# Sixteen-head attention on 32-row tiles of PE, with one copy of the keys

## The chip, the cores and the metric

The kernel runs on all 8 cores of one Trainium2 chip. Each core computes one of the 8 batch entries (512 tokens of width 128) with the same program and no exchange. The metric is the device time in microseconds of the slowest core. The engines are named as in the profile: PE (TensorE, its matrix products), PEld (its weight loads), DVE (VectorE), ACT (ScalarE), POOL (GpSimd), SP (SyncE, which issues transfers).

## The reference

Six stages, each on the layer norm of the running `x` and added to it: `ffn0` (4 experts of 512, top 2 of a router with a hidden layer), `att0`, `ffn0` again, `ffn1` (16 experts of 256), `att1` (one head), `ffn1` again. The change is in `att0`, causal attention with 16 heads of 8 dimensions:

```python
q = (x @ Wq.T).reshape(B, T, H, Dh).transpose(0, 2, 1, 3)   # H = 16, Dh = 8, T = 512
k = (x @ Wk.T).reshape(B, T, H, Dh).transpose(0, 2, 1, 3)
v = (x @ Wv.T).reshape(B, T, H, Dh).transpose(0, 2, 1, 3)
logits = jnp.einsum('bhqd,bhkd->bhqk', q, k) * Dh ** -0.5
logits = jnp.where(causal_mask, -finfo.max, logits)          # strictly upper triangle
attn = softmax(logits); out = einsum('bhqk,bhkd->bhqd', attn, v) ...
return out @ Wo.T
```

## The kernel before

**Heads and groups.** Each head has 32 rows (`ROWS`): for q its high part, its low part, its high part again, then minus the largest logit in two parts; for k high, high, low, then ones. One product over these 32 rows gives the logit with its rounding corrected (and shifted). Four heads fill the 128 partitions, so there are 4 groups (`GROUPS`, `GH` = 4 heads each). `q_rows` and `k_rows` hold tokens on partitions; `queries(g)` and `keys(g)` (L649, L662) transpose a group into PSUM and it is copied to `qT` and `kT`.

**Masked copies of k.** A product over all 128 partitions would add up four heads. So `kT` holds 16 slots of 128 x 512, one per head, in which the rows of the other three heads are zero. For groups 0 and 1 ACT makes the four copies with `scale=m.heads[:, h:h+1]` (L806). For groups 2 and 3 ACT copies the bank to `xTh` or `xTl` (L809) and POOL multiplies it by the columns of `heads` (L960), counted by `kt_pool`.

**First pass.** For each group six items (`FIRST`): query tiles 3, 2, then 1 and 0, for two pairs of heads. PE writes each head's logits into a bank of its own, rows of queries on partitions (L683; 512 columns for tile 3, 384 for tile 2, twice 256 for tiles 1 and 0), then adds the causal mask by a bf16 product with `ident_b` (L689). DVE takes the largest of each row (L886). There are two pairs of banks: item u waits for the reduction of item u-2. After six items DVE writes the maxima into `q_rows` (L896, L898), and `shift(g)` transposes them (L697) into `qTm`.

**Second pass.** Twelve units per group, over key tiles `TILES_OF = ((0,), (1, 3), (2,))` and four heads each: PE makes the shifted logits with keys on partitions (L718; 512, 384 and 128, or 256 columns), ACT takes the exponential into `pT` (L829), and POOL zeroes what lies above the diagonal (L969). In the last group, units 4 to 11, PE adds the mask instead (L721, after each L718). Two banks for groups 0 to 2, four for the last. `values(g, j)` (L739) multiplies by `v` with the head's 32 output columns, four heads on four groups of 32 PSUM partitions; `gather` copies that out and `average` transposes it (L751) and divides.

**Order.** `att0_items()` writes out one order for all engines: the second pass of group g-1 is woven between the first-pass items of group g, with `shift`, `values`, `gather`, `average` and the transposes of groups 2 and 3 at fixed places. PE keeps this order strictly. At the end come short runs of idle products (L137) and the output projection.

Of the kernel before, what the change touches and what calls it, by code (L numbers as in the profile page):

```python
# [17 lines left out]
F32R = mybir.dt.float32r  # L18
BF16 = mybir.dt.bfloat16
ALU = mybir.AluOpType  # L20
ACT = mybir.ActivationFunctionType
AX = mybir.AxisListType

P = 128
D = 128
CORES, S = 8, 512
# [5 lines left out]
def f32(ap):  # L32
    return ap.bitcast(F32)
# [30 lines left out]
NORM_SIGNALS = "stats rstd xn turned xh xl "  # L64
# [450 lines left out]
def ffn_pool(g, m, w, sig, run, beside):  # L515
# [8 lines left out]
    for e in range(1, E - plan.ending + 1):  # L524
        g.wait_ge(sig["scaled"], run * (E - 1) + e + 1)
        if e > 1:
# [9 lines left out]
GH = HEADS // GROUPS  # L536
# [12 lines left out]
SHIFT_AT = 1  # L549
AFTER_UNIT = {7: ("values", 0, 0), 10: ("values", 0, 1), 11: ("values", 0, 3)}  # L550
AFTER_NEXT = {2: ("values", 1, 2), 3: ("gather", 1), 6: ("average", 1)}
ATT0_SIGNALS = (NORM_SIGNALS + "vstep qkv k_hi rows v_copied q_turned k_turned qt kt k_raw kt_pool logit largest max_hi qmax qmt qtm shifted exped masked "
                "ready pv pv_out pvt recip o o_turned oh ol proj added")


def att0_items():


    items = [("turn",)] + [("project", j) for j in range(CH)]
    items += [("queries", 0), ("keys", 0), ("queries", 1), ("keys", 1)]  # L560
    seconds, passed = [(g, u) for g in range(GROUPS) for u in range(NU)], 0

    def second(until):
        nonlocal passed
        for g, u in seconds[passed:until]:
            items.append(("second", g, u))
            for table in (AFTER_NEXT, AFTER_UNIT):
                if u in table and g >= table[u][1]:
                    what, back, *tile_no = table[u]
                    items.append((what, g - back, *tile_no))  # L570
        passed = max(passed, until)

    cols = [sum(i + 1 for i in tiles) for tiles, _ in FIRST]
    for g in range(GROUPS):
        done = 0
        for a in range(NA):
            items.append(("first", g, a))
            done += cols[a]
            if a == NA - 1:
                items.append(("largest", g))  # L580
            if g == 0 and a in ROWS_AT:
                items.append(ROWS_AT[a])
            target = NU * (g - 1 + done / sum(cols)) - LEFT
            if g > 0 and a == SHIFT_AT:
                items.append(("shift", g - 1))
            second(max(0, int(min(target, NU * (g if a > SHIFT_AT else g - 1)))))
    items.append(("shift", GROUPS - 1))
    second(len(seconds))
    last = GROUPS - 1
    return items + [("values", last, VALUE_TILES[-1]), ("gather", last), ("average", last), ("output",)]  # L590


def units_before(j):
# [19 lines left out]
def att0_tensor(t, m, w, sig):  # L613
# [3 lines left out]
    def take_misc(signal, value):  # L617

        if misc_free:
            t.wait_ge(*misc_free.pop())  # L620
        misc_free.append((signal, value))
# [29 lines left out]

    def keys(g):

        if g == 1:
            take_misc(sig["kt"], 2 * GH)
        if g == 2:
            t.wait_ge(sig["kt"], GH)
        if g == 3:
            take_misc(sig["k_raw"], 2)
        _, k_bank = row_banks(m, g)  # L660
        for j in range(CH):
            ins = t.transpose(tile(k_bank, j), m.k_rows[:, j, g * P:(g + 1) * P], m.ident[:, :])  # L662
        ins.then_inc(sig["k_turned"], 1)

    def first_pass(g, a):

        (tiles, pair), u = FIRST[a], g * NA + a
        if a == 0:
            t.wait_ge(sig["qt"], g + 1)
        if u < 2:  # L670

            t.wait_ge(sig["v_copied"], 2 * (u + 1))
        if u >= 2:
            t.wait_ge(sig["largest"], u - 1)
        outs = [ring[2 * (u % 2) + k] for k in range(2)]
        for k in range(2):
            if a < 2:

                t.wait_ge(sig["kt" if g < 2 else "kt_pool"], (g % 2) * GH + 2 * pair + k + 1)
            at = 0  # L680
            for i in tiles:
                wide = max((i + 1) * P, 2 * P)
                t.matmul(outs[k][:, at:at + wide], m.qT[:, g, i * P:(i + 1) * P], m.kT[:, g * GH + 2 * pair + k, 0:wide],  # L683
                         start=at == 0, stop=False, skip_group_check=True)
                at += wide

        first, n = tiles[0] * P, len(tiles) * P
        for k in range(2):
            ins = t.matmul(outs[k][:, first:first + n], m.ident_b[:, :], m.mask_b[:, 0:n], start=False, stop=True, skip_group_check=True)  # L689
        ins.then_inc(sig["logit"], 1)  # L690
# [9 lines left out]
    def second_pass(g, u):  # L700

        k = g * NU + u
        if u == 0:
            t.wait_ge(sig["qtm"], g + 1)
        if k == 0:

            t.wait_ge(sig["qt"], 3)
            t.wait_ge(sig["k_raw"], 1)
        if g < GROUPS - 1 and k >= 2:
            t.wait_ge(sig["exped"], k - 1)  # L710
        if g == GROUPS - 1 and u < RING0:
            t.wait_ge(sig["largest"], GROUPS * NA)
        if g == GROUPS - 1 and u >= RING0:
            t.wait_ge(sig["exped"], k - RING0 + 1)
        (h, js), at, masked = UNITS[u], 0, masked_in_bank(g, u)
        for j in js:
            out = second_bank(m, g, u)[:, at:at + KEY_COLS[j]]
            ins = t.matmul(out, m.kT[:, g * GH + h, j * P:(j + 1) * P], m.qTm[:, g % 2, j * P:S], start=True, stop=not masked)  # L718
            if masked:

                ins = t.matmul(out[:, 0:P], m.mask_b[:, 0:P], m.ident_b[:, :], start=False, stop=True)  # L721
            at += KEY_COLS[j]
        ins.then_inc(sig["shifted"], 1)

# [54 lines left out]
def att0_scalar(a, m, w, sig, beside):  # L779
# [20 lines left out]
    def keys(g):  # L800
        a.wait_ge(sig["k_turned"], g + 1)
        _, k_bank = row_banks(m, g)
        if g < 2:

            for h in range(GH):
                a.activation(m.kT[:, g * GH + h, :], k_bank, ACT.Copy, scale=m.heads[:, h:h + 1]).then_inc(sig["kt"], 1)  # L806
        else:

            a.activation((m.xTh, m.xTl)[g - 2][:, :], k_bank, ACT.Copy).then_inc(sig["k_raw"], 1)  # L809

    def shift(g):
        if g == GROUPS - 1:
# [133 lines left out]
def att0_pool(g, m, sig, scratch_free):  # L946

    g.wait_ge(*scratch_free)
    q_rows, k_rows = (x[:, :, :].rearrange("p j (h r) -> p (j h) r", r=ROWS) for x in (m.q_rows, m.k_rows))
    g.memset(q_rows[:, :, 3 * HD:ROWS], 0.0).then_inc(sig["ready"], 1)  # L950
    g.memset(k_rows[:, :, 3 * HD:3 * HD + 2], 1.0)
    g.memset(k_rows[:, :, 3 * HD + 2:ROWS], 0.0).then_inc(sig["ready"], 1)
    g.memset(m.v[:, :, :, HD:HD + 1], 1.0).then_inc(sig["ready"], 1)
    norm_pool(g, m, sig, 0)
    g.memset(m.v[:, :, :, HD + 1:ROWS], 0.0).then_inc(sig["ready"], 1)
    for k in range(2):

        g.wait_ge(sig["k_raw"], k + 1)
        for h in range(GH):
            g.tensor_tensor(m.kT[:, (k + 2) * GH + h, :], f32((m.xTh, m.xTl)[k][:, :]), m.heads[:, h:h + 1].to_broadcast([P, S]),  # L960
                            ALU.mult).then_inc(sig["kt_pool"], 1)
    for k in range(GROUPS):

        for j in VALUE_TILES:
            if masked_in_bank(k, units_before(j) - 1):
                continue
            g.wait_ge(sig["exped"], k * NU + units_before(j))
            block = m.pT[k % 2][:, :, KEY_AT[j]:KEY_AT[j] + P]
            g.affine_select(out=block, in_=block, compare_op=ALU.is_ge, fill=0.0, base=0, pattern=[[0, GH], [1, P]],  # L969
                            channel_multiplier=-1).then_inc(sig["masked"], 1)  # L970
# [162 lines left out]
def att1_pool(g, m, sig):  # L1133
# [9 lines left out]
WARM_LOGITS, WARM_OUTPUT, WARM_SCORES = 6, (6, 6, 6), 8  # L1143
STAGES = (("ffn0", 0), ("att0", 0), ("ffn0", 1), ("ffn1", 0), ("att1", 0), ("ffn1", 1))
PIECE = 512
SMALL = {"ident": P, "rank": 16, "heads": GH, "L0_rb1": 2, "L0_router2": 8, "L0_b1": 16, "L0_b2": 4, "L0_rb2": 4,
         "L1_b1": 32, "L1_b2": 16, "L1_rb2": 16}
SMALL_AT = {n: sum(list(SMALL.values())[:i]) for i, n in enumerate(SMALL)}

# [1 line left out]
def program(nc, A, out):  # L1151
    with ExitStack() as ctx:
# [10 lines left out]
        m.X, m.xn = sb("X_s", [P, CH, D]), sb("xn", [P, CH, D])  # L1163
        small = sb("small_s", [P, sum(SMALL.values())])
        part = {n: small[:, SMALL_AT[n]:SMALL_AT[n] + k] for n, k in SMALL.items()}
        m.ident, m.rank, m.heads = part["ident"], part["rank"], part["heads"]
        m.neg_half, m.euler, m.warm = sb("neg_half", [P, CH]), sb("euler", [P, CH * 4]), sb("warm", [P, 3])
        m.ln_stats, m.ln_mv = sb("ln_stats", [P, CH, 6]), sb("ln_mv", [P, CH, 2])
        m.ln_ve, m.ln_rstd = sb("ln_ve", [P, CH]), sb("ln_rstd", [P, CH])
# [67 lines left out]
        m.scaled = [at("ffn", f"scaled{e}", [P, S]) for e in range(RING)]  # L1237
        m.q_rows, m.k_rows = (at("att0", n, [P, CH, HEADS * ROWS]) for n in ("q_rows", "k_rows"))
        m.v = at("att0", "v", [P, CH, HEADS, ROWS])
        m.qT, m.kT = at("att0", "qT", [P, GROUPS, S], F32R), at("att0", "kT", [P, HEADS, S], F32R)  # L1240

        m.o, m.pv = m.k_rows[:, :, 0:D], m.xn[:, :, :].rearrange("p j d -> p (j d)")
        m.rot, m.rot2, m.probs, m.probsT = ([at("att1", f"{n}{i}", [P, S]) for i in range(2)] for n in ("rot", "rotx", "probs", "probsT"))
# [216 lines left out]
def layouts(x):  # L1460
# [11 lines left out]
    def rows(b):  # L1472
# [4 lines left out]
    q, k = x["L1_attn_wq"], x["L1_attn_wk"]  # L1477
    small = {
        "ident": np.eye(P, dtype=np.float32), "rank": rows(np.arange(16, 0, -1, dtype=np.float32)),
        "heads": np.repeat(np.eye(GH, dtype=np.float32), ROWS, axis=0),  # L1480
        "L0_rb1": column(x["L0_ffn_rb1"]), "L0_router2": x["L0_ffn_rW2"].reshape(2, P, -1).transpose(1, 0, 2).reshape(P, -1),
        "L0_b1": column(x["L0_ffn_be1"]), "L0_b2": x["L0_ffn_be2"].T, "L0_rb2": rows(x["L0_ffn_rb2"]),
        "L1_b1": column(x["L1_ffn_b1"]), "L1_b2": x["L1_ffn_b2"].T, "L1_rb2": rows(x["L1_ffn_br"]),
# [23 lines left out]
```

## Time and profile before

| | |
|---|---|
| median of 3 runs | 294.95 us (294.62 to 295.27) |
| the profiled execution | 293.83 us, span of its slowest core 292.1 us |
| PE busy in the span | 268.8 us (92%) |
| DVE, ACT, POOL busy | 197.3, 184.9, 126.1 us |
| the change's stretch of `att0` | about 55.8 to 105.4 us |
| L683 x64, L718 x64, L739 x128 on PE | 16.2, 18.6, 11.9 us of records |

Records of PE products overlap in the pipeline, so their busy time is longer than the time they add; the chain of waits cuts them where the next begins. A chain piece is the time from the end of the piece before to its own end. "128*128" or "128*32" behind an operation gives the rows and columns of PE that it uses.

### The profile page before, as it was taken

What the parts mean: (1) busy time and instruction counts of PE and PEld (TensorE: products, weight loads), DVE (VectorE), ACT (ScalarE), POOL (GpSimd) and SP (SyncE); (2) the same over time, 40 slices, a digit from 0 to 9 for tenths busy, and PEclk for the clock granted to TensorE, in tenths of its full rate; (3) what the DMA queues carried; (4) which work ended last, traced back from release to release, by engine and by line L of the source; (5) the groups of instructions that cost most, each with busy time, mean ns of one, the idle gap of its engine ahead of it and who ended that gap; (6) DMA issues with size and microseconds to landing.
All of it is one profiled execution on the core that took longest, in us unless ns stands there. A gap on an engine that the chain in (4) does not pass through costs nothing.

```text
span 292.1 us, 3908 instructions; the slowest of 8 cores (277.4 to 292.1 us)
## 1 busy us (share of the span) xinstructions
PE 268.8 (92%) x1416; PEld 208.2 (71%) x1416; DVE 197.3 (68%) x370; ACT 184.9 (63%) x290; POOL 126.1 (43%) x110
## 2 busy tenths in 40 slices
PE   5797977989999998979996999999999999999996
PEld 3585846656666567858775788887877788788885
DVE  3268467797666215597779899888655784876673
ACT  2797832746656778868735878787016278777760
POOL 4575255066122106595629573536410110754451
PEclk9799999799999999999998788888888888888888
DMA  6999510000000000004000364442000002734221
GB/s 151 225 316 322 185 37 0 2 1 0 2 0 2 0 2 0 2 1 140 6 0 2 127 149 75 88 85 58 1 2 0 0 2 59 197 99 84 76 68 36
DMA packets 9234, 19.00 MB, mean 65 GB/s; under 512 B 1112, under 2 KB 2392, under 8 KB 8960
## 3 DMA queue, kind: packets, MB, share of 16 engines
q1 hardware_dynamic: 9216, 18.77, 25.0%
q8 instruction: 11, 0.18, 0.3%
q14 instruction: 7, 0.06, 0.1%
HBM read 18.42 MB, written 0.34 MB: 64 GB/s over the span
## 4 chain that ended last, share of the span: by engine, by line
PE 69%; DVE 15%; POOL 5%; ACT 5%; DMA 4%; issue 2%; SPq 0%; DVEq 0%; POOLq 0%
PE psum L195 7%; PE psum L196 6%; PE psum L199 6%; PE psum L269 6%; PE psum L260 6%; PE psum L261 6%; PE psum L718 4%; PE psum L683 4%; PE psum L137 3%; POOL ffn_scaled L529 3%; PE psum L739 3%; PE psum L275 3%; DVE ffn_gl L454 2%; DMA kept_L_w_raw<-in_L_w 2%; PE psum L1042 1%
## 5 line engine op out<-in xcount | busy, mean ns | idle before, releaser
L454 DVE TENSOR_TENSOR ffn_gl<-ffn_g,ffn_gh 128x1024 fp32r<-128x1024 f32 x48 | 76.5, 1593 | 27.3 <-ACT ffn_gh L336 27.2
L331 ACT ACTIVATE ffn_g<-psum,small_s 128x512 f32<-128x512 f32 x96 | 64.1, 686 | 25.6 <-PE psum L199 24.5
L529 POOL TENSOR_TENSOR ffn_scaled<-ffn_scaled,ffn_scaled 128x512 f32<-128x512 f32 x30 | 48.1, 1605 | 57.5 <-DVE ffn_scaled L459 56.5
L336 ACT ACTIVATE ffn_gh<-ffn_g 128x1024 fp32r<-128x1024 f32 x48 | 50.8, 1059 | 1.4
L261 PE MATMUL psum<-ffn_gh,kept_L_w_low 128*128 128x512 f32 x96 | 40.6, 423 | 0.0
L196 PE MATMUL psum<-xTh,kept_L_w_low 128*128 128x512 f32 x96 | 40.5, 422 | 0.0
L459 DVE SCALAR_TENSOR_TENSOR ffn_scaled<-psum,small_s,ffn_rep 128x512 f32<-128x512 f32 (+1 forms) x44 | 30.1, 695 | 10.3 <-PE psum L269 5.2
L886 DVE TENSOR_REDUCE neg_max<-psum 128x2 f32<-128x1024 f32 (+3 forms) x32 | 25.0, 820 | 9.2 <-PE psum L689 9.0
L829 ACT ACTIVATE probs_pT<-psum 128x512 f32<-128x512 f32 (+1 forms) x48 | 23.2, 527 | 12.6 <-PE psum L718 10.4
L195 PE MATMUL psum<-xTh,high_L_w 128*128 128x512 f32 x64 | 27.6, 431 | 1.0 <-ACT xTh L152 1.0
L260 PE MATMUL psum<-ffn_gh,high_L_w 128*128 128x512 f32 x64 | 28.1, 440 | 0.1
L199 PE MATMUL psum<-xTl,high_L_w 128*128 128x512 f32 x64 | 27.6, 431 | 0.0
L137 PE MATMUL psum<-mask_b,ident_b 128*128 128x256 bf16 x172 | 23.5, 295 | 2.4 <-POOL ident_b L1435 2.4
L1320 POOL TENSOR_TENSOR kept_L_w_low<-kept_L_w_raw,high_L_w 128x512 fp32r<-128x512 f32 x16 | 25.4, 1621 | 0.0
L269 PE MATMUL psum<-ffn_gl,high_L_w 128*128 128x512 f32 x64 | 23.1, 448 | 0.0
L131 POOL TENSOR_TENSOR ln_rstd<-ln_ve,neg_half 128x2 f32<-128x2 f32 x12 | 8.8, 730 | 33.3 <-DVE ln_ve L100 33.0
L261 PEld LDWEIGHTS psum<-ffn_gh,kept_L_w_low 128*128 128x128 f32 x96 | 20.1, 210 | 4.2
L196 PEld LDWEIGHTS psum<-xTh,kept_L_w_low 128*128 128x128 f32 x96 | 20.0, 209 | 4.0
L137 PEld LDWEIGHTS psum<-mask_b,ident_b 128*128 128x128 bf16 x172 | 17.6, 105 | 6.3 <-POOL ident_b L1435 2.4
L152 ACT ACTIVATE xTh<-psum 128x256 fp32r<-128x256 f32 x12 | 4.2, 379 | 27.4 <-PE psum L144 27.4
L718 PE MATMUL psum<-kept_qTm,att_kT 128*128 128x384 f32 (+2 forms) x64 | 18.6, 368 | 0.4 <-ACT probs_pT L829 0.4
L969 POOL TENSOR_SCALAR_AFFINE_SELECT probs_pT<-probs_pT 128x512 f32<-128x512 f32 x13 | 8.1, 635 | 23.4 <-ACT probs_pT L829 23.4
(177 smaller groups left out, 475.4 us busy)
## 6 DMA issues: line engine op xcount, KB each, us to landing
ffn_rep<-weights SPq DMA_DIRECT2D x40, 256.0 KB, 4.0
kept_L_w_raw<-in_L_w SPq DMA_DIRECT2D x2, 2048.0 KB, 14.9
kept_L_w_raw<-in_L_w SPq DMA_DIRECT2D x8, 256.0 KB, 8.8
cos_sin<-in_cos_sin SPq DMA_DIRECT2D x1, 512.0 KB, 17.8
kept_L_proj_raw<-in_L_proj SPq DMA_DIRECT2D x1, 320.0 KB, 17.3
X_s<-in_X SPq DMA_DIRECT2D x1, 256.0 KB, 3.2
kept_L_qkvo_raw<-in_L_qkvo SPq DMA_DIRECT2D x1, 256.0 KB, 7.3
out<-X_s SPq DMA_DIRECT2D x2, 128.0 KB, 1.8
```

The costliest lines, as they stand in the source:

```text
L137: t.matmul(bank[:, 0:2 * P], m.ident_b[:, :], m.mask_b[:, :], start=True, stop=True)
L195: t.matmul(out, wh, m.xTh[:, :], start=True, stop=False)
L196: t.matmul(out, wl, m.xTh[:, :], start=False, stop=False)
L199: return t.matmul(out, wh, m.xTl[:, :], start=False, stop=True)
L260: t.matmul(out, w.w2h[:, cols[k]], m.gh[s % RING][:, k, :], start=first and k == 0, stop=False)
L261: t.matmul(out, w.w2l[:, cols[k]], m.gh[s % RING][:, k, :], start=False, stop=False)
L269: ins = t.matmul(out, w.w2h[:, cols[k]], m.gl[s % RING][:, k, :], start=False, stop=last and k == PAIR - 1)
L331: a.activation(m.g[s % RING][:, k, :], H[n % HBANKS], ACT.Gelu, bias=w.b1[:, n:n + 1]).then_inc(sig["g_done"], 1)
L336: a.activation(m.gh[s % RING][:, :, :], m.g[s % RING][:, :, :], ACT.Copy).then_inc(sig["gh"], 1)
L454: v.tensor_tensor(m.gl[s % RING][:, :, :], m.g[s % RING][:, :, :], f32(m.gh[s % RING][:, :, :]), ALU.subtract).then_inc(sig["gl"], 1)
L529: g.tensor_tensor(now, now, last, ALU.add).then_inc(sig["summed"], 1)
L718: ins = t.matmul(out, m.kT[:, g * GH + h, j * P:(j + 1) * P], m.qTm[:, g % 2, j * P:S], start=True, stop=not masked)
```

## The change

`kT` has one slot per group, 128 x 512, as `qT` has. ACT copies all four groups itself, one copy each; the copies of L806, L809 and L960 and the `heads` columns of the small input are gone, and with them the signals `k_raw` and `kt_pool`. The products of both passes take only the 32 partitions of their head from both operands. In the first pass the loops are exchanged, so that two heads' products of one query tile follow each other. Masks, transposes and the products with `v` are as before.

```diff
+def head_rows(h):
+    return slice(h * ROWS, (h + 1) * ROWS)
...
     def keys(g):
-        if g == 1:
-            take_misc(sig["kt"], 2 * GH)
+        if g % 2 == 1:
+            take_misc(sig["kt"], g + 1)
         if g == 2:
-            t.wait_ge(sig["kt"], GH)
-        if g == 3:
-            take_misc(sig["k_raw"], 2)
+            t.wait_ge(sig["kt"], 1)
...
     def first_pass(g, a):
         if a == 0:
             t.wait_ge(sig["qt"], g + 1)
+            t.wait_ge(sig["kt"], g + 1)
...
-        for k in range(2):
-            if a < 2:
-                t.wait_ge(sig["kt" if g < 2 else "kt_pool"], (g % 2) * GH + 2 * pair + k + 1)
-            at = 0
-            for i in tiles:
-                wide = max((i + 1) * P, 2 * P)
-                t.matmul(outs[k][:, at:at + wide], m.qT[:, g, i * P:(i + 1) * P], m.kT[:, g * GH + 2 * pair + k, 0:wide],
+        at = 0
+        for i in tiles:
+            wide = max((i + 1) * P, 2 * P)
+            for k in range(2):
+                rows = head_rows(2 * pair + k)
+                t.matmul(outs[k][:, at:at + wide], m.qT[rows, g, i * P:(i + 1) * P], m.kT[rows, g, 0:wide],
                          start=at == 0, stop=False, skip_group_check=True)
-                at += wide
+            at += wide
...
     def second_pass(g, u):
-            t.wait_ge(sig["k_raw"], 1)
+            t.wait_ge(sig["kt"], 3)
...
-            ins = t.matmul(out, m.kT[:, g * GH + h, j * P:(j + 1) * P], m.qTm[:, g % 2, j * P:S], start=True, stop=not masked)
+            rows = head_rows(h)
+            ins = t.matmul(out, m.kT[rows, g, j * P:(j + 1) * P], m.qTm[rows, g % 2, j * P:S], start=True, stop=not masked, skip_group_check=True)
...
 # ACT
-        if g < 2:
-            for h in range(GH):
-                a.activation(m.kT[:, g * GH + h, :], k_bank, ACT.Copy, scale=m.heads[:, h:h + 1]).then_inc(sig["kt"], 1)
-        else:
-            a.activation((m.xTh, m.xTl)[g - 2][:, :], k_bank, ACT.Copy).then_inc(sig["k_raw"], 1)
+        a.activation(m.kT[:, g, :], k_bank, ACT.Copy).then_inc(sig["kt"], 1)
...
 # POOL
-    for k in range(2):
-        g.wait_ge(sig["k_raw"], k + 1)
-        for h in range(GH):
-            g.tensor_tensor(m.kT[:, (k + 2) * GH + h, :], f32((m.xTh, m.xTl)[k][:, :]), m.heads[:, h:h + 1].to_broadcast([P, S]),
-                            ALU.mult).then_inc(sig["kt_pool"], 1)
```

## Rows read from the trace of the kernel before

**Rows 1.** List of cores: span, mean granted clock of PE.
```profile
core 4: 292.1 us, clock 0.898
```

**Rows 2.** Stretches, core 4: PE, PEld, DVE, ACT, POOL busy, clock, DMA share, GB/s.
```profile
52.00:54.00 2.00, 1.67 (x6) 1.00 (x5) 1.06 (x5) 1.28 (x4) 0.00 (x0) 0.50 0.00 0
55.76:66.00 10.24, 8.94 (x57) 5.86 (x56) 9.00 (x13) 6.46 (x12) 5.25 (x6) 1.00 0.01 2
66.00:94.00 28.00, 27.80 (x208) 17.62 (x208) 19.60 (x33) 18.24 (x37) 8.88 (x13) 1.00 0.01 1
94.00:105.40 11.40, 10.88 (x97) 5.82 (x98) 1.93 (x4) 6.88 (x16) 2.02 (x4) 1.00 0.00 0
```

**Rows 3.** Chain of waits, core 4: start, length, engine and line.
```profile
55.80 0.47 PE psum L683
...
56.28 0.50 PE psum L683
...
63.52 0.32 DVE att_q_rows L896
...
63.86 0.97 DVE att_q_rows L898
...
105.44 0.76 PE psum L137 x6
```

**Rows 4.** The same chain, where products follow one another.
```profile
66.02 0.62 PE psum L683 x2
...
68.73 0.47 PE psum L683 x4
...
82.08 1.00 PE psum L739 x8
83.08 0.67 PE psum L683 x2
...
84.17 0.45 PE psum L683 x2
...
86.41 0.36 PE psum L739 x8
86.76 0.55 PE psum L683 x2
...
87.95 0.35 PE psum L683 x2
```

**Rows 5.** L960, L898, L896 over the span: count, ns min/median/max, first and last start.
```profile
L960 POOL TENSOR_TENSOR att_kT<-xTh,small_s x4: 1039/1040/1040, 60.8 to 63.7; 128x512 fp32r<-128x512 f32 x4
...
L898 DVE TENSOR_TENSOR att_q_rows<-neg_max,att_q_rows x4: 189/192/972, 63.9 to 93.2; 128x16 f32<-128x16 f32 x4
...
L896 DVE CAST att_q_rows<-neg_max x4: 182/184/308, 63.5 to 93.0; 128x16 fp32r<-128x16 f32 x4
```

**Rows 6.** Timeline of PE: start, length of the run, engine, line, tiles, count.
```profile
55.76 0.19 PEld L683 LDWEIGHTS psum<-att_kT,att_qT 128*128 128x128 f32 x1 [0.21 <-DVE att_qT L878]
...
61.45 0.54 PEld L683 LDWEIGHTS psum<-att_kT,att_qT 128*128 128x128 f32 x4
...
82.01 0.16 PEld L739 LDWEIGHTS psum<-probs_pT,att_v 128*32 128x32 f32 x8
...
102.93 0.23 PE L721 MATMUL psum<-ident_b,mask_b 128*128 128x128 bf16 x1
...
103.09 0.85 PE L739 MATMUL psum<-probs_pT,att_v 128*32 128x384 f32 x8
```

**Rows 7.** Timeline of the last group's masked units.
```profile
97.56 3.54 ACT L829 ACTIVATE probs_pT<-psum 128x512 f32<-128x512 f32 x7 [0.40 <-PE psum L718]
...
99.00 0.23 PE L721 MATMUL psum<-ident_b,mask_b 128*128 128x128 bf16 x1
...
99.19 0.23 PE L721 MATMUL psum<-ident_b,mask_b 128*128 128x128 bf16 x1
...
99.50 0.23 PE L721 MATMUL psum<-ident_b,mask_b 128*128 128x128 bf16 x1
```

More of the change, by code:

```diff
@@ L551 @@
 AFTER_NEXT = {2: ("values", 1, 2), 3: ("gather", 1), 6: ("average", 1)}
-ATT0_SIGNALS = (NORM_SIGNALS + "vstep qkv k_hi rows v_copied q_turned k_turned qt kt k_raw kt_pool logit largest max_hi qmax qmt qtm shifted exped masked "
+ATT0_SIGNALS = (NORM_SIGNALS + "vstep qkv k_hi rows v_copied q_turned k_turned qt kt logit largest max_hi qmax qmt qtm shifted exped masked "
                 "ready pv pv_out pvt recip o o_turned oh ol proj added")
@@ L717, in second_pass @@
             out = second_bank(m, g, u)[:, at:at + KEY_COLS[j]]
-            ins = t.matmul(out, m.kT[:, g * GH + h, j * P:(j + 1) * P], m.qTm[:, g % 2, j * P:S], start=True, stop=not masked)
+            rows = head_rows(h)
+            ins = t.matmul(out, m.kT[rows, g, j * P:(j + 1) * P], m.qTm[rows, g % 2, j * P:S], start=True, stop=not masked, skip_group_check=True)
             if masked:
-                ins = t.matmul(out[:, 0:P], m.mask_b[:, 0:P], m.ident_b[:, :], start=False, stop=True)
+                ins = t.matmul(out[:, 0:P], m.mask_b[:, 0:P], m.ident_b[:, :], start=False, stop=True, skip_group_check=True)
             at += KEY_COLS[j]
@@ L1145 @@
 PIECE = 512
-SMALL = {"ident": P, "rank": 16, "heads": GH, "L0_rb1": 2, "L0_router2": 8, "L0_b1": 16, "L0_b2": 4, "L0_rb2": 4,
+SMALL = {"ident": P, "rank": 16, "L0_rb1": 2, "L0_router2": 8, "L0_b1": 16, "L0_b2": 4, "L0_rb2": 4,
          "L1_b1": 32, "L1_b2": 16, "L1_rb2": 16}
@@ L1165, in program @@
         part = {n: small[:, SMALL_AT[n]:SMALL_AT[n] + k] for n, k in SMALL.items()}
-        m.ident, m.rank, m.heads = part["ident"], part["rank"], part["heads"]
+        m.ident, m.rank = part["ident"], part["rank"]
         m.neg_half, m.euler, m.warm = sb("neg_half", [P, CH]), sb("euler", [P, CH * 4]), sb("warm", [P, 3])
@@ L1239, in program @@
         m.v = at("att0", "v", [P, CH, HEADS, ROWS])
-        m.qT, m.kT = at("att0", "qT", [P, GROUPS, S], F32R), at("att0", "kT", [P, HEADS, S], F32R)
+        m.qT, m.kT = at("att0", "qT", [P, GROUPS, S], F32R), at("att0", "kT", [P, GROUPS, S], F32R)
         m.o, m.pv = m.k_rows[:, :, 0:D], m.xn[:, :, :].rearrange("p j d -> p (j d)")
@@ L1479, in layouts @@
         "ident": np.eye(P, dtype=np.float32), "rank": rows(np.arange(16, 0, -1, dtype=np.float32)),
-        "heads": np.repeat(np.eye(GH, dtype=np.float32), ROWS, axis=0),
         "L0_rb1": column(x["L0_ffn_rb1"]), "L0_router2": x["L0_ffn_rW2"].reshape(2, P, -1).transpose(1, 0, 2).reshape(P, -1),
```

## The prediction

> **What bounds the kernel now.** I read the list of cores first: the slowest core, whose rows are used throughout, takes 292.1 us [rows 1]. The reader should then go to the chain of waits, cut to the attention stage. Between 66 and 105 us it is PE nearly throughout: L683, L718 and L739 follow one another with few pieces of other engines. The table of stretches says the same from the other side [rows 2]: from 66 to 94 us PE is busy 27.80 of 28.00 us while DVE has 19.60 and ACT 18.24. Before 66 us DVE counts too: 9.00 of 10.24 us, and the chain goes through L896 and L898 [rows 3]. From 94 to 105.4 us PE is busy 10.88 of 11.40. So what the change does to PE's time between 66 and 105 us is paid almost one for one, and what it takes off ACT, DVE or POOL counts only before 66 us. After 105 us the chain goes on with PE and DVE pieces of the attention's end [rows 3] and no transfer issued earlier; a shift of the attention's end moves the end of the kernel by as much.
>
> The profiled execution took 293.83 us, its span 292.1, and the median of the runs is 294.95. I make the sum against 293.83 and add 1.1.
>
> I cut the stage in three: A, 55.8 to 66 us (all of group 0's first pass and (1,0), (1,1)); B, 66 to 94 (first passes (1,2) to (3,5), 16 items, with some 31 units of the second pass); C, 94 to 105.4 (the last 17 units and their masks).
>
> **Removed: masked copies.** The first product waits for one copy, as before, but the second had to wait for the second of ACT's eight L806 copies: 0.47 and 0.50 us in the chain, where a pair with both operands ready takes 0.62 us, first weight load included [rows 3, 4]. That gives 0.36 us back at the start of DVE's reductions. The later copies cost the chain nothing, since DVE's reductions are behind them.
>
> POOL's eight L960 products (1.04 us each, two batches of four, the first from 60.8 us to its last start at 63.7) have nobody waiting for them. But they ran beside L896 and L898: those took 0.32 and 0.97 us in the chain, and 0.18 and 0.19 in the other groups, and the long one ended just as a batch of POOL's did [rows 3, 5]. Both stand on the chain. Without POOL's work I expect 0.2 each: minus 0.91. Together minus 1.27 us, all in A. The `heads` columns of the small input and the smaller tile `kT` cost and give nothing: they are read or placed under the first stage's loads.
>
> **Moved: which rows of PE work.** After the change L683 and L718 use 32 rows of PE; the mask products (L689, L721), all transposes and L739 stay as they are. Two questions follow: do neighbouring heads' products then run at once, and what does it cost PE to go from 32 rows to 128 and back?
>
> *Overlap, the gain.* A pair of 512-column products of L683 takes 0.45 us, a pair of 384 takes 0.35, four of 256 take 0.47; the last are set by weight loads, four in 0.54 of which one alone is 0.19, so 0.12 each [rows 4, 6]. If weight loads of different rows go one after another, a second product starts 0.12 after the first: a 512 pair saves 0.10, a 384 pair 0.05, the 256 ones nothing. If loads and products both run side by side, each halves: 0.22, 0.17, 0.24. B has four, six and six such items: 0.7 us saved or 3.3. Of the second pass only units that directly follow each other can overlap, and of one head never the two key tiles: four pairs of whole 512, four of 384 and 128, two of 256, so 0.4 or 2.0 us. B in all: 1.1 to 5.3 us. The row nearest to it is L739, which already uses four groups of 32 columns: eight short loads in 0.16 us, and eight 512-column products in some 0.85 us, half a pair's rate per product [rows 4, 6]. So tiles do run side by side here. Since some second units wait for their bank in between, I take 3.4 us.
>
> On this the Trainium skill ("TensorE: Matmul & The Clock Gate", Part 3: Packing small matmuls) goes further: products with 32 contraction rows in different row groups are concurrent, four of 512 columns measured 3.07 times as fast. By that B would save the full 5.3 us and my total would be about 2 us lower; the L739 rows agree for column groups only, and none of before shows row groups.
>
> *Switches, the cost.* I wrote the order of items out and counted where the rows in use change. Before, only L739 differs: 30 changes. After, there are 105: each first pass goes into 32 rows and out to its mask, each transpose and each masked block of the last group does it again. 75 are new: 16 in A, 37 in B, 22 in C.
>
> What one costs is seen at L739 alone. Eight of its products take 1.00 and 0.36 us for 512 and 128 columns: 1.67 ns per column of all eight, which leaves 0.147 us that no column accounts for. Then the next L683 pair takes 0.67 us (512) or 0.55 (384) where elsewhere it takes 0.45 and 0.35: another 0.20 us, for its weight load comes only once PE is free [rows 4]. A round trip is 0.35 us, a switch 0.17. From below the price is zero, if rows mix freely; a middle row is L721 to L739, 0.16 us from start to start [rows 6] with 0.05 of columns, so 0.11; from above it is 0.22, if the 0.12 us load of 128 columns is exposed at each entry where L739's is short. I take 0.17, the nearest row.
>
> The Trainium skill ("TensorEngine Tiling (Array Packing)", Key Properties) says that changing the tiling mode, unlike changing the tile within it, drains TensorE. That speaks against this change and the 0.147 us at L739 agrees; without such a drain the sum would be that of rival 1.
>
> **The sum.**
> - A: minus 1.27 for the copies. Of 16 switches four sit at (1,0) and (1,1), under reductions of over 1 us each; the other 12 lie in a loop in which PE is in the chain from item to item: plus 2.0. Overlap (0.3 to 1.3): minus 0.9. Net minus 0.2.
> - B: 37 x 0.17 = 6.3, minus 3.4: plus 2.9.
> - C: 22 x 0.17 = 3.7, minus 0.2 for three 512 products in a row, minus 0.3 that ACT covers: seven exponentials take 3.54 us there, 0.51 each, about what PE's units take, so the cover is thin [rows 7]. Plus 3.2.
>
> Together plus 5.9: 299.7 for such an execution, and 300.8 on the median; part of B's switches come where PE waits anyway, so I say 300.5 us.
>
> **The rivals.**
> 1. *Rows mix freely (22%).* The other side: no drain between 32 and 128 rows. It decides from below 0.08 us per switch (75 x 0.08 is what the gains, 1.3 + 0.9 + 3.4 + 0.2, add up to). Then A gives 2.2, B from 1.1 to 5.3 and C 0.2: some 4.5 us, so 290.5. For it: the 0.147 us is seen for columns only, and row groups may be easier. Against: going in and out of L739 both leave a mark.
> 2. *Full price, loads one by one (12%).* 0.22 per switch, little overlap: A plus 1.1, B 8.1 minus 1.1, C plus 4.6: 12.7 us, 307.6. For it: each entry must load 128 columns anew. Against: L739's loads.
> 3. *Both small (15%).* At 0.11 per switch: A minus 0.9, B plus 0.7, C plus 1.9: 1.7 us, 296.6; with a bit more overlap no change.
> 4. *The clock drops (4%).* If products on a quarter of the rows keep PE less awake, it is granted the lower level. At 52 to 54 us it had 0.50, the 1.2 GHz level [rows 2], some three us after PE had stood idle for the layer norm. At that level columns take twice as long; in B that is most of 28 us of chain: over 310 us. Against: L739's runs leave it at 1.00 [rows 2].
>
> **Numbers.** My case, 0.17 per switch with half to all of the overlap, has 47%: 297.5 to 303.5. The two signs share the chance, so the range reaches from rival 1's centre to the middle between mine and rival 2's: 290 to 304.5, leaving out about 1 in 10 at each end. A measurement here tells 0.2% from nothing. Slower: my case, rivals 2 and 4 and most of 3, 73%; same 4%; faster 23%.
>
> **What would show it.** In the profile after: L896 and L898 of the first group at 0.2 us each; DVE's first reduction some 0.3 us earlier; the L683 pairs overlapping, their ends closer than 0.2 us; between an L683 pair and its mask, and from a mask to the next L718, 0.15 us or more that is no column's; the masks of the last group, now 0.19 to 0.31 us apart [rows 7], at about twice that; the clock at 1.00 throughout. I am wrong if masks follow their products as closely as before (rival 1), or if the pairs do not overlap (rival 2).

## The result: 7.5% slower, and the profile after

The changed kernel takes 317.19 us in the median of 4 runs, the kernel before 294.78 beside it: a ratio of 1.075 (95% interval 1.065 to 1.086). The forecast was 300.5 us with a range of 290 to 304.5. The sign is as forecast; the size is about four times the forecast one, and the time lies outside the range. The profiled execution took 316.56 us, 22.7 more than that of before. In some executions the cores of one die are granted a lower clock and the time is some per cent longer; ratios given with an interval leave these executions out, medians and figures without an interval do not.

From the page of the changed kernel: the span, PE's busy tenths in 40 slices, and the clock granted in them.

```profile
span 314.8 us, 3890 instructions; the slowest of 8 cores (299.2 to 314.8 us)
...
PE   5597997999999999989798989999999999999996
...
PEclk9699999965555555799999968888888888888887
```

The clock falls in the ninth slice and is at half to the sixteenth, that is through the attention stage. PE is as "busy" as before: an engine at half its clock looks like a full one in that line. The stretches of core 7 (columns as in [rows 2]) show the fall and the return:

```profile
60.00:65.00 5.00, 4.19 (x29) 2.08 (x27) 4.76 (x9) 1.23 (x3) 0.00 (x0) 0.96 0.00 0
65.00:70.00 5.00, 5.00 (x26) 3.04 (x26) 3.51 (x6) 3.32 (x7) 0.64 (x1) 0.50 0.00 0
90.00:95.00 5.00, 5.00 (x30) 2.12 (x29) 2.35 (x2) 1.88 (x5) 0.00 (x0) 0.50 0.00 0
120.00:125.00 5.00, 5.00 (x23) 1.56 (x22) 0.00 (x0) 1.75 (x4) 0.00 (x0) 0.50 0.00 0
130.00:135.00 5.00, 4.89 (x45) 4.36 (x44) 3.26 (x17) 4.50 (x10) 0.52 (x1) 1.00 0.00 0
```

On all eight cores the clock goes from 1.00 to 0.50 between 63 and 68 us, that is from the 2.4 to the 1.2 GHz level, and comes back between 127 and 132 us, as the idle full-row products (L137) and the next stage's products run; four cores have a few us above 0.50 in between. In [rows 2] the same stretch stood at 1.00 throughout. From the first product of the first pass to the last of the products with `v` the stage takes 70.7 to 72.4 us on the eight cores, where before it took 49.3 (core 1: 50.9). That is the whole difference; from the end of the stage to the end of the span core 7 takes 187.5 us, before 187.7.

The chain of waits of core 7 (L685, L691, L721, L724, L742 are the old L683, L689, L718, L721, L739; L893 and L895 the old L896 and L898), first at the full clock, then at half:

```profile
54.94 0.42 PE psum L685 x2
55.36 0.23 PE psum L691 x2
...
57.34 0.22 PE psum L691 x2
...
59.56 0.33 PE psum L691 x2
...
62.17 0.19 DVE att_q_rows L893
...
62.39 0.19 DVE att_q_rows L895
...
75.45 1.44 PE psum L742 x8
...
89.23 0.72 PE psum L685
89.95 0.33 PE psum L691 x2
...
104.60 1.87 PE psum L742 x8
```

The reader should compare with [rows 3, 4]. At the full clock the first 512-column pair takes 0.42 us with its weight load (before 0.97, as the second product waited for its copy; 0.56 with 128 rows and one copy, in e1 below), the mask after it 0.22 or, with 256 columns, 0.33, and L893 and L895 take 0.19 each instead of 0.32 and 0.97. At half the clock a 512-column pair takes 0.72 and the mask pair after it 0.33. The eight products with `v` of 512 columns, which the change doesn't touch, take 1.87 us where [rows 4] has 1.00; the 1.44 are eight of 384 columns.

### The profile page after: what moved, and what is told of

Read it like the earlier page. It is cut to its first block, busy times and chain, and to the rows that moved or that the text cites. A ratio compares the mean times of both kernels' runs of the same rounds, so it can differ in the third digit from the quotient of the medians.

```text
span 314.8 us, 3890 instructions; the slowest of 8 cores (299.2 to 314.8 us)
## 1 busy us (share of the span) xinstructions
PE 291.9 (93%) x1416; PEld 211.0 (67%) x1416; DVE 199.6 (63%) x370; ACT 183.0 (58%) x284; POOL 117.5 (37%) x102
## 4 chain that ended last, share of the span: by engine, by line
PE 75%; DVE 13%; POOL 3%; ACT 3%; DMA 2%; issue 2%; POOLq 1%; SPq 0%; DVEq 0%
PE psum L721 7%; PE psum L195 7%; PE psum L196 7%; PE psum L199 7%; PE psum L742 6%; PE psum L269 6%; PE psum L261 6%; PE psum L260 6%; PE psum L137 4%; PE psum L275 3%; PE psum L685 2%; PE psum L691 2%; DMA kept_L_w_raw<-in_L_w 2%; DVE ffn_gl L454 2%; POOL ffn_scaled L529 2%
## 5 line engine op out<-in xcount | busy, mean ns | idle before, releaser
L454 DVE TENSOR_TENSOR ffn_gl<-ffn_g,ffn_gh 128x1024 fp32r<-128x1024 f32 x48 | 78.8, 1643 | 24.7 <-ACT ffn_gh L336 24.3
L529 POOL TENSOR_TENSOR ffn_scaled<-ffn_scaled,ffn_scaled 128x512 f32<-128x512 f32 x30 | 46.5, 1551 | 56.6 <-DVE ffn_scaled L459 55.9
L336 ACT ACTIVATE ffn_gh<-ffn_g 128x1024 fp32r<-128x1024 f32 x48 | 50.9, 1060 | 1.4
L826 ACT ACTIVATE probs_pT<-psum 128x512 f32<-128x512 f32 (+1 forms) x48 | 23.9, 526 | 35.4 <-PE psum L721 27.3
L960 POOL TENSOR_SCALAR_AFFINE_SELECT probs_pT<-probs_pT 128x512 f32<-128x512 f32 x13 | 8.1, 635 | 58.8 <-ACT probs_pT L826 58.8
L721 PE MATMUL psum<-kept_qTm,att_kT 32*128 32x384 f32 (+3 forms) x64 | 26.8, 592 | 1.2 <-ACT probs_pT L826 1.2
L137 PE MATMUL psum<-mask_b,ident_b 128*128 128x256 bf16 x172 | 24.2, 300 | 2.4 <-POOL ident_b L1426 2.4
L721 PEld LDWEIGHTS psum<-kept_qTm,att_kT 32*128 32x128 f32 x64 | 13.8, 289 | 17.9 <-ACT probs_pT L826 11.2
L137 PEld LDWEIGHTS psum<-mask_b,ident_b 128*128 128x128 bf16 x172 | 17.9, 107 | 6.9 <-POOL ident_b L1426 2.4
```

The costliest lines, as they stand in the source:

```text
L137: t.matmul(bank[:, 0:2 * P], m.ident_b[:, :], m.mask_b[:, :], start=True, stop=True)
L336: a.activation(m.gh[s % RING][:, :, :], m.g[s % RING][:, :, :], ACT.Copy).then_inc(sig["gh"], 1)
L454: v.tensor_tensor(m.gl[s % RING][:, :, :], m.g[s % RING][:, :, :], f32(m.gh[s % RING][:, :, :]), ALU.subtract).then_inc(sig["gl"], 1)
L529: g.tensor_tensor(now, now, last, ALU.add).then_inc(sig["summed"], 1)
L721: ins = t.matmul(out, m.kT[rows, g, j * P:(j + 1) * P], m.qTm[rows, g % 2, j * P:S], start=True, stop=not masked, skip_group_check=True)
```

## The experiments

I use "stage" for the time from the first start of a first-pass product to the last start of a product with `v`: 49.3 us before, 71 to 72 in the changed kernel. Kernels that ran together share one reference; it was 285.86 us for the first four, 294.94 for the next four and 294.60 for the last two, so ratios are to be compared, not times.

**All 128 rows, one copy (e1_full_rows).**

```diff
 def head_rows(h):
-    return slice(h * ROWS, (h + 1) * ROWS)
+    return slice(0, P)
```

> The changed kernel with its one copy of k, but both passes' products take all 128 rows again; the logits then add up the four heads of a group, so the separation of heads is left out. Theory 1 (the clock follows the rows that the products use): the clock stays at 1.00 through the attention stage, the stage is shorter than before by what the copies cost, 1.3 us, so about 293.5 us. Rival (the clock falls because the copies' removal or the new order leaves PE idle at other moments): the clock falls here too, and the time is near 317 us.

Measured: 284.51 us, ratio 0.997 (0.994 to 1.000). The clock is 1.00 on all cores from 45 to 136 us; here stretches of core 3, then L895, the old L898, of core 2 (columns as in [rows 5]):

```profile
65.00:70.00 5.00, 5.00 (x34) 3.20 (x33) 3.47 (x8) 3.58 (x7) 1.35 (x3) 1.00 0.00 0
...
100.00:110.00 10.00, 9.77 (x93) 7.19 (x92) 4.13 (x20) 8.49 (x19) 1.28 (x2) 1.00 0.01 2
```

```profile
L895 DVE TENSOR_TENSOR att_q_rows<-neg_max,att_q_rows x4: 189/190/191, 62.6 to 91.2; 128x16 f32<-128x16 f32 x4
```

The stage takes 48.0 to 48.1 us, 1.2 less than before. So the removal of the copies and the new order leave the clock alone, and give about what the prediction gave them (1.27). The 32 rows are what the changed kernel has besides.

**32 rows, all copies kept (e2_rows_with_copies).** The kernel before, with

```diff
-    ... m.qT[:, g, i * P:(i + 1) * P], m.kT[:, g * GH + 2 * pair + k, 0:wide] ...
+    rows = head_rows(2 * pair + k)
+    ... m.qT[rows, g, i * P:(i + 1) * P], m.kT[rows, g * GH + 2 * pair + k, 0:wide] ...
```

and the same in the second pass; the loops over heads and tiles are exchanged as in the change.

> The kernel before, with all its masked copies and ACT's and POOL's work, but both passes' products take only the head's 32 rows. Theory 1: the clock falls to 0.50 at 62 to 68 us as in the changed kernel, about 318 us. Rival (it is the copies): the clock stays, 293 to 296 us.

Measured: 312.02 us, ratio 1.094 (1.085 to 1.103); stage 72.9 to 75.1 us. Core 3:

```profile
60.00:65.00 5.00, 3.47 (x26) 1.91 (x24) 4.52 (x7) 1.25 (x3) 4.87 (x5) 1.00 0.01 2
65.00:70.00 5.00, 3.98 (x20) 2.22 (x20) 4.36 (x5) 2.04 (x4) 3.15 (x4) 0.63 0.00 0
...
85.00:90.00 5.00, 5.00 (x26) 2.48 (x26) 2.79 (x8) 2.65 (x5) 1.12 (x2) 0.50 0.00 0
```

The rows, with the order of the loops, bring it down; e1 has that order too and stays at 1.00, so the rows do it. It is slower than the changed kernel by about the copies, and by the first item, which here waits for both of its pair's copies.

**First pass only on 32 rows (e3_first_pass_only)**, the edit above without the second pass.

> The kernel before with copies; only the first pass's products take 32 rows, the second pass's take 128. If the clock falls only where most of PE's work is on few rows, it stays at 1.00 here and the time is 290 to 296 us, by overlap minus switches. If any use of 32 rows, or the switching by itself, brings it down: over 310 us.

Measured: 290.10 us, ratio 1.017 (1.002 to 1.032); stage 53.2 to 55.6 us. Core 3:

```profile
65.00:70.00 5.00, 4.53 (x18) 2.32 (x18) 4.00 (x4) 2.16 (x4) 2.80 (x3) 0.60 0.00 0
70.00:75.00 5.00, 5.00 (x24) 3.48 (x28) 2.41 (x6) 2.87 (x6) 0.64 (x1) 0.50 0.00 0
85.00:90.00 5.00, 5.00 (x40) 2.54 (x38) 4.18 (x8) 2.74 (x7) 1.22 (x2) 1.00 0.00 0
```

**Second pass only on 32 rows (e4_second_pass_only)**, the other half.

> The kernel before with copies; only the second pass's products take 32 rows. Same two theories as for the first pass alone: clock 1.00 and 293 to 299 us (the masked units switch at each key tile), or a lower clock and over 305 us.

Measured: 296.48 us, ratio 1.039 (1.015 to 1.063); stage 57.2 to 62.8 us. Core 3:

```profile
65.00:70.00 5.00, 4.72 (x27) 2.90 (x28) 4.10 (x6) 3.13 (x7) 3.68 (x5) 1.00 0.00 0
...
85.00:90.00 5.00, 5.00 (x38) 2.52 (x38) 3.28 (x3) 2.54 (x7) 0.70 (x2) 1.00 0.00 0
100.00:110.00 10.00, 9.79 (x47) 4.40 (x51) 1.24 (x3) 5.43 (x11) 0.79 (x2) 0.73 0.00 0
```

Neither of my two outcomes came pure. With the first pass alone the clock falls at 58 to 68 us, where the stage is almost all first pass, and is back at 1.00 before 80, when the second pass (here on 128 rows) is woven in. With the second pass alone it stays at 1.00 up to 99 us on seven cores and falls in the last group, where no first pass is left (core 6, whose clock was already low at 53 to 60 us, also falls at 70). The clock is low where the 32-row products are most of what PE does.

This kernel also shows prices at the full clock. The chain of core 3 (L724 is the old L718, L688 the old L683, L727 the old L721), then two rows of its timeline:

```profile
66.45 0.58 PE psum L688 x2
...
76.88 0.43 PE psum L724 x2
...
101.69 0.16 PE psum L727
...
102.22 0.16 PE psum L727
```

```profile
76.81 0.50 PE L724 MATMUL psum<-kept_qTm,att_kT 32*128 32x512 f32 x2
...
77.99 0.49 PE L724 MATMUL psum<-kept_qTm,att_kT 32*128 32x512 f32 x1
```

Two 512-column products of neighbouring heads add 0.43 us; from first start to last end they take 0.50, and one alone takes 0.49: they overlap fully. After such a pair the 128-row pair of L688 takes 0.58 us, where [rows 4] has 0.35 for 384 columns: 0.2 us for the switch and the load. A mask of the last group takes 0.16 us where the old chain has 0.07, and the masks stand 0.41 to 0.53 us apart, in [rows 7] 0.19 to 0.31. The old chain, core 4:

```profile
66.64 0.13 PE psum L689 x2
...
99.17 0.07 PE psum L721
```

**64 rows (e5_rows64).** As with 32 and all copies, but

```diff
+def head_rows(h):
+    return slice(h // 2 * 2 * ROWS, (h // 2 + 1) * 2 * ROWS)
```

The heads of a pair now share their 64 rows, so they can't overlap, and PE has as much to do as before.

> The kernel before with its copies; both passes' products take the 64 rows that hold their head and one neighbour (whose rows of k are zero in the copy). Theory 1 (the clock follows how many rows the products use): on half the rows the clock falls in fewer stretches than on a quarter, a time between before and the run with 32 rows, 1.01 to 1.06 times before. Rival (any switching of the row tiles brings it down): 1.08 to 1.10 times before, as with 32 rows.

Measured: 316.73 us in the profiled execution, 327.35 and 329.16 in two others, beside 294.94; there is no interval. In the profiled one (1.07) the stage takes 76.9 to 81.2 us on seven cores, 64.1 on the eighth, whose clock came back from 83 to 110 us. Core 3, then the chain of core 2 ahead of the fall (L689 is the old L683):

```profile
60.00:65.00 5.00, 4.76 (x30) 3.00 (x30) 3.84 (x7) 1.40 (x3) 4.72 (x5) 1.00 0.01 2
65.00:66.40 1.40, 0.25 (x3) 0.07 (x2) 1.36 (x3) 0.00 (x0) 1.40 (x3) 1.00 0.00 0
70.00:75.00 5.00, 5.00 (x24) 3.33 (x24) 2.62 (x5) 2.93 (x6) 0.64 (x1) 0.50 0.00 0
85.00:90.00 5.00, 5.00 (x24) 2.32 (x24) 1.92 (x2) 2.16 (x4) 0.00 (x0) 0.50 0.00 0
```

```profile
57.22 0.69 PE psum L689 x2
...
60.99 0.66 PE psum L689 x4
```

My expectation of something between was wrong: the clock falls with 64 rows as with 32, and the stage is longer than with 32 (72.9 to 75.1), since nothing overlaps. Whether the number of rows counts or any division of the rows, these runs do not separate. The run tells more than it was built for. Its first pair takes 0.69 us and its four 256-column products 0.66 at the full clock, so overlap doesn't leave PE idle here; yet the clock stays at 0.50 while PE is busy 5.00 of 5.00 us. Just ahead of the fall PE does stand idle, 0.25 of 1.40 us busy, while it waits for DVE's maxima of group 0. The kernel before has that wait too. On seven of its cores the clock stays at 1.00 through it; on core 1 it falls and, with products on 128 rows, is back after 3 us:

```profile
68.00:71.00 3.00, 3.00 (x11) 2.31 (x11) 2.07 (x3) 1.58 (x3) 0.94 (x1) 0.50 0.00 0
71.00:74.00 3.00, 3.00 (x24) 2.36 (x27) 1.99 (x4) 2.42 (x6) 0.64 (x1) 1.00 0.00 0
```

So the wait may set the moment of a fall; what keeps the clock down for tens of us is the rows.

**Idle products ahead of the items (e8_warm2_1, e10_warm4_2).** The changed kernel with

```diff
         outs = [ring[2 * (u % 2) + k] for k in range(2)]
+        keep_warm(t, m, outs[0], 2)                      # 4 in e10
...
+            if j == js[0]:
+                keep_warm(t, m, second_bank(m, g, u), 1)  # 2 in e10
```

> The changed kernel with idle products on all 128 rows put in (256 columns, bf16, into the bank that the next product overwrites): two ahead of each first-pass item and one ahead of each second-pass unit, 96 in all, each some 0.11 us at the full clock. Theory 1: they hold the clock at 1.00 for most of the stage; 10 us of idle products minus what row tiles and missing copies give, so 1.00 to 1.03 times before. Rival (the 32-row products or the switches themselves bring the clock down, whatever is beside them): clock 0.50 as before, over 1.10 times before.

Measured: 332.64 to 353.30 us in four executions beside 294.94; there is no interval. The stage takes 74 to 101 us; the clock is 1.00 from 60 to 70 us, falls on all cores between 70 and 74 us and then differs from core to core. Core 2:

```profile
65.00:70.00 5.00, 5.00 (x29) 2.31 (x28) 2.58 (x4) 2.55 (x5) 0.44 (x1) 1.00 0.00 0
...
75.00:80.00 5.00, 5.00 (x20) 1.52 (x18) 1.22 (x1) 0.98 (x2) 1.22 (x2) 0.50 0.00 0
```

Here the idle products fill the wait for the maxima: PE is busy 5.00 of 5.00 us ahead of the fall at 70 us. So the clock falls without any idle time of PE in the records.

> As the run with two and one, with four idle products ahead of each first-pass item and two ahead of each unit, 192 in all, 20 us of them at the full clock. Theory 1: clock 1.00 nearly throughout, 1.03 to 1.06 times before, so more PE work makes the kernel faster than the changed one. Rival: over 1.12 times before.

Measured: 329.89 us, ratio 1.118 (1.109 to 1.126); the stage takes 78.1 us on four cores and 83 on the others, whose clock falls at 124 or 125 us. Core 3:

```profile
100.00:110.00 10.00, 10.00 (x74) 4.66 (x72) 3.47 (x5) 4.30 (x9) 1.27 (x2) 1.00 0.01 2
```

The smaller dose missed my expectation: it does not hold the clock, and at half the clock each idle product costs double. The larger dose holds it through most of the stage. In the traces both kernels change the rows in use 168 times in the stage, the changed kernel 103 times; what differs between the two is only the full-row work, which speaks for rows and against switches. But it is no gain, and above my 1.03 to 1.06: 20 us of idle products and their own switches.

**Each mask five times (e11_masks5).** The changed kernel with

```diff
-        for k in range(2):
+        for k in [0, 1] * 5:
             ins = t.matmul(outs[k][:, first:first + n], m.ident_b[:, :], m.mask_b[:, 0:n], ...)
```

and five of each mask of the last group. These are products on 128 rows, at places where PE is on 128 rows anyway.

> The changed kernel with each mask product made five times instead of once (the mask adds up, all masked values stay far below any logit): 144 more pairs or single products on 128 rows, 16 us at the full clock, and no change of rows that the changed kernel does not have already. Theory 1 (rows set the clock): 1.00 through most of the stage. The stage then takes 49.3 us (before), minus 1.2 for the copies, plus 16, plus what the switches cost at the full clock less the overlap; if that is 6 to 9 us, as the run with 192 idle products bounds it, 70 to 73 us, equal to the changed kernel at half the clock. Rival (the switches themselves bring the clock down): 0.50 for most of it and over 90 us.

Measured: 308.11 and 308.52 us beside 294.60 (1.047, without an interval; the changed kernel's is 1.065 to 1.086), so some 2.6% faster than the changed kernel, each against its own reference, with some 16 us more work on PE. The stage takes 62.2 us on six cores, on which the clock stays at 1.00 (core 1 and core 4 fall at 104 and 105 us: 67.9 and 70.3). I had expected 70 to 73 us: the 6 to 9 us that I allowed for switches beyond the overlap are not there. Core 7, stretches and chain (L685, L691, L721 as in the changed kernel, L725 its mask of the last group, L699 the transposes of `shift`):

```profile
70.00:75.00 5.00, 5.00 (x50) 3.02 (x48) 2.54 (x7) 2.89 (x6) 1.09 (x2) 1.00 0.00 0
...
100.00:110.00 10.00, 9.14 (x84) 4.79 (x84) 1.92 (x5) 5.35 (x12) 2.49 (x4) 1.00 0.01 2
```

```profile
57.92 0.67 PE psum L691 x10
...
66.93 0.40 PE psum L685 x2
...
82.00 0.31 PE psum L721
82.31 0.12 PE psum L685 x2
82.43 1.20 PE psum L691 x10
...
101.01 0.59 PE psum L699 x4
...
106.73 0.39 PE psum L725 x5
...
117.40 0.76 PE psum L137 x6
```

All switches of the changed kernel are here and the clock holds, so they are not what brings it down. The added masks also fill PE's wait for the maxima, but e4 has that wait and 82 changes of rows and holds 1.00 to 99 us. And the stage less its added masks is short, which the next section uses.

**POOL's copies later (e9_pool_later, e12_pool_later_again).** The kernel before, all on 128 rows:

```diff
-    for k in range(2):
+    def masked_keys(k):
         g.wait_ge(sig["k_raw"], k + 1)
         ...
+    g.wait_ge(sig["qmax"], 1)
+    masked_keys(0)
     for k in range(GROUPS):
         for j in VALUE_TILES:
             ...
+            if k == 0 and j == 3:
+                masked_keys(1)
```

> The kernel before, all products on 128 rows and all copies made; only POOL's eight masked copies of groups 2 and 3 are moved: the first four wait for the maxima of group 0 (L898), the other four come after the third mask of group 0. If L898 took 0.97 us because POOL worked beside it, it takes 0.2 us now and the kernel gains 0.9 us, ratio 0.997. Rival (it was slow for another reason, as its first execution): unchanged, ratio 1.000. A third outcome: the later copies delay the masks of group 0 and the gain is lost.

Measured: 293.67 us, ratio 0.996 (0.989 to 1.003). L898 on core 7:

```profile
L898 DVE TENSOR_TENSOR att_q_rows<-neg_max,att_q_rows x4: 186/190/192, 62.7 to 91.3; 128x16 f32<-128x16 f32 x4
```

No execution of L898 takes more than 0.192 us now, the first of the four among them; in [rows 5] one took 0.972. So POOL's work beside it was the cause, not its place. The stage takes 48.3 to 48.4 us, 0.9 less.

> The same kernel as the run in which POOL's masked copies come later, repeated for its interval: the stage was 0.9 us shorter in the trace (48.4 against 49.3 us), so ratio 0.997; if the kernel gains nothing end to end, 1.000.

Measured: 293.93 us, ratio 0.997 (0.994 to 1.001), stage 48.4 us again. The middle is the expected gain and both traces show it in the stage; both timed intervals reach 1, so end to end the gain is not shown.

## Why the prediction was wrong

**The step that failed is the clock.** All terms of the sum are taken at the full clock, and "the clock at 1.00 throughout" was to be a sign of it. That the clock drops was rival 4 with 4%, against the argument that "L739's runs leave it at 1.00". Those use all 128 rows and a quarter of the columns, and stand between full products; they say nothing of products on a quarter of the rows. The runs show: 32 rows bring it down with all copies kept (e2), full rows with the rest of the change don't (e1), switches don't (e11, and e8 against e10), idle PE isn't needed (e8), and it follows the places where 32-row products prevail (e3, e4). The stage then takes 22 us more. My price for this rival, over 310 us, held; its chance was too low.

The Trainium skill ("TensorE: Matmul & The Clock Gate", Part 1) says that the clock depends on how busy PE has been. In e8 PE is busy in the records for all of the 5 us ahead of the fall, and in e5 the clock stays at half while PE is busy throughout, so the records' busy time was not the measure here; what exactly is counted, no run here shows.

**Removed copies: right.** Forecast 1.27 us; e1's stage is 1.2 shorter, and in the changed kernel the time from the first product of the first pass to the first of the second is 9.5 us where it was 10.8. L893 and L895 take 0.19 as said. POOL as the reason was an inference from times; e9 shows it. One reading was off: the 0.62 us of [rows 4] that I set against the first 512-column pair is a 384-column pair, and e1 has 0.56 for the 512-column one. The rest of A missed: forecast were plus 2.0 for switches and minus 0.9 for overlap, but the 9.5 us of the changed kernel, ahead of the fall, are as short as e1's 9.5 to 9.6 without row tiles. The two cancel.

**Overlap and switches at the full clock: the sum had the wrong sign in B.** The changed kernel never runs B at 1.00, so I take e11 less its added masks. Per first-pass item these are 0.67 less 0.22 us (128 columns) or 1.20 less 0.33. From 66.93 to 101.01 us it has ten of the one and six of the other: 34.1 less 9.7 is 24.4 us, where before took 28.0. As up to 2.0 us of waits for other engines in the old chain may have covered some added masks, B would be 1.6 to 3.6 us shorter; forecast was 2.9 longer. The chain is core 7's; the stage is 62.2 us on all six cores at 1.00. Two terms were mis-sized:
- *Overlap*, forecast 3.4 of at most 5.3. I counted pairs within an item and between units. But a second-pass unit is often followed by a first-pass item that also uses 32 rows, and these overlap too: in the chain above four 256-column products add 0.12 us behind a unit, where [rows 4] has 0.47. On overlap of row groups the Trainium skill ("TensorE: Matmul & The Clock Gate", Part 3), which calls products in different row groups concurrent, was nearer than my reduction of it: e4's pair takes 0.50 us, one alone 0.49.
- *Switches*, forecast 0.17. A mask pair behind a pair takes 0.22 instead of 0.13, so 0.09 going out; going in, the pair with its load takes 0.37 to 0.43 us for 384 or 512 columns, where [rows 4] has 0.35 to 0.55 and 0.45 to 0.67. The 0.2 us that I took over from L739 is seen where 128 rows come back with a fresh f32 load (e4), which the changed kernel does only at its transposes.

*C*, forecast plus 3.2: e11 takes 16.4 us from 101.01 to 117.40, less twelve times 0.23 (a mask of 0.39 there, 0.16 in e4) is 13.6, against 11.4 before: plus 2.2. The direction and the order of size hold, and the sign named for it came: the masks stand about twice as far apart (e4). A mask after every key tile is the one place where switches win. With the 0.5 us that I took off for overlap and ACT, 2.7 us for 22 switches are 0.12 each, near rival 3's 0.11 and not my 0.17.

Together the changed kernel would be faster than before if the clock held: A minus 1.2, B minus 1.6 to 3.6, C plus 2.2, so 0.6 to 2.6 us, where 5.9 slower was forecast. That is an estimate from these rows, not run. The sign would have been rival 1's, though not its reason: switching has a price, 0.09 to 0.2 us, it is only less than what overlap and copies give. (Rival 1's own terms, 2.2, 3.4 and 0.2, add up to 5.8 us and not to its 4.5.) What is open is whether some cheap full-row work could hold the clock; e11 pays 16 us for it, e8's 10 us were not enough.

**The numbers.** The upper end of the range, 304.5, was set between my case and rival 2 and left rival 4 out as one case in twenty-five. In a stage in which PE ends nearly every wait, a change of what PE's array does needs the clock as a main case.

## What to carry to other kernels

When a change makes products use fewer rows of PE in a stage that PE bounds, look at the granted clock first: overlap and the saved copies are worth an estimated 0.6 to 2.6 us of the stage's 49, the loss of the clock cost 22. Zero rows in a full-row product are not waste if they keep the clock; here masked copies cost 1.2 us and kept 22. And where a short instruction takes several times its usual 0.19 us just while another engine works, it can pay to move the other engine's work (0.9 us of the stage here).

## What the runs showed of the hardware that I had not expected

- With products on 32 or on 64 of the 128 rows the clock falls to 0.50 and stays there although PE is busy all the time (e8, 32 rows: 5.00 of 5.00 us ahead of the fall; e5, 64 rows: 5.00 of 5.00 us at 0.50); full-row products with three quarters zeros hold 1.00 (the kernel before, [rows 2]).
- More PE work made the kernel faster: five masks for one, 1.047 against 1.075 times before, the first of them without an interval.
- Two 512-column products on neighbouring 32-row groups take 0.50 us in the records, one takes 0.49 (e4), and products of different passes overlap too (e11: 0.12 us for four of 256 columns behind a unit).
- Going from 32-row products to a bf16 mask on 128 rows costs 0.09 us (e4: 0.16 where the old chain has 0.07); to an f32 product on 128 rows with a fresh load 0.2 us (e4: 0.58 for 0.35).
